# A four-layer graph network: first tiles split inside the aggregation, its loops unrolled, out-degrees moved to a dense stage, and the join of turned halves moved from ScalarE to GpSimd

## The diff under test

On all engines but TensorE, the lists of the first four layers change:

- The high and low parts of the next layer's tiles 0 and 1 are both made inside the aggregation (ScalarE after tiles 5 and 6, VectorE after tiles 5 and 6). The dense stage then makes those of tile i + 2 behind the products of tile i.
- The aggregation loops of ScalarE and VectorE are written out instead of looped, and bn_aggr writes `mv` itself where it wrote `mv_now` and a copy followed.
- The out-degrees go from L1A's aggregation to its dense stage, between `phi` and `hi` of a tile; their scrap output goes to the space of `cstage`.
- The join goes from ScalarE to GpSimd. GpSimd handles tiles 0 and 1 of the next layer during the aggregation, then alternates between parting tile i + 1 and joining tile i.
- SyncE issues the transposes of tiles 0 and 1 ahead of a weight load that they stood behind.

```diff
@@ -114,7 +114,7 @@
     top, _ = place("top", [P, 1], F32)
     top1, _ = place("top1", [1, 1], F32)
 
-    junk, _ = place("junk", [P, NP], BF16, relued_at)
+    junk, _ = place("junk", [P, NP], BF16, cstage_at)
 
     halves, _ = place("halves", [P, 2, 2, D], U16, z_at)
     halvesT, _ = place("halvesT", [P, 2, 2, KF, P], U16, relued_at)
@@ -396,10 +396,11 @@
             rows += [(VSLOT[s], CONVS[s]["bias"], s - 2) for s in (L1B, L2, L3A, L3B)]
             loads = [("w", n) for n in range(2, len(weights))]
             order = [("f", 0), ("f", 1), ("f", 2), ("v", rows[0]), ("v", rows[1])]
-            order += [("t", b) for b in range(NT)] + loads[:1] + [("v", rows[2]), ("s", None)] + loads[1:3]
-            order += [("v", rows[5])] + [("h", (L1A, i)) for i in range(NT)]
-            order += loads[3:4] + [("v", rows[6])] + loads[4:5] + [("h", (L1B, i)) for i in range(NT)]
-            order += loads[5:7] + [("h", (L2, i)) for i in range(NT)]
+            turns = {s: [("h", (s, i)) for i in range(NT)] for s in (L1A, L1B, L2)}
+            order += [("t", b) for b in range(NT)] + loads[:1] + [("v", rows[2]), ("s", None)] + loads[1:2]
+            order += turns[L1A][:2] + loads[2:3] + [("v", rows[5])] + turns[L1A][2:]
+            order += loads[3:4] + turns[L1B][:2] + [("v", rows[6])] + loads[4:5] + turns[L1B][2:]
+            order += loads[5:6] + turns[L2][:2] + loads[6:7] + turns[L2][2:]
             order += [("v", rows[3]), ("v", rows[4]), ("v", rows[7]), ("v", rows[8])] + loads[7:]
             for kind, what in order:
                 if kind == "t":
@@ -414,8 +415,6 @@
                     s, i = what
                     if (s, i) == (L1A, 0):
                         sp.wait_ge(counts_out, NW + 2)
-                    if (s, i) == (L1B, 0):
-                        sp.wait_ge(deg_out_done, NT + 1)
                     sp.wait_ge(parted, nth(s, i))
                     if nth(s, i) > 2:
                         sp.wait_ge(joined, nth(s, i) - 2)
@@ -500,6 +499,8 @@
 
 
                     pool.wait_ge(agg_ready, tile(s, i - 1))
+                    if s == L1A:
+                        pool.wait_ge(deg_out_done, NT + 1)
                     if s == L2:
                         pool.wait_ge(swapped, 32)
                     nc.gpsimd.tensor_copy(stage_of(s, 0), columns(s, i)).then_inc(coarse_set, 1)
@@ -534,7 +535,7 @@
                         nc.gpsimd.tensor_tensor(x[:, bass.ds(i, 1), :], x[:, bass.ds(i, 1), :],
                                                 own[:, bass.ds(i, 1), :], ALU.add).then_inc(x_done, 1)
 
-                def part(i):
+                def halve(s, i):
 
                     if s == L1B:
                         pool.wait_ge(t_done, tile(L1A, i))
@@ -547,30 +548,57 @@
                     nc.gpsimd.tensor_copy(halves[:, i % 2, :, :],
                                           own[:, i, :].bitcast(U16).rearrange("p (f h) -> p h f", h=2)).then_inc(parted, 1)
 
+                def join(s, i):
+
+                    r = i % 2
+                    pool.wait_ge(turned_in[r], 8 * (nth(s, i - r) + 1))
+                    pool.wait_ge(lo_done, tile(s, i - 2))
+                    nc.gpsimd.tensor_copy(
+                        zT[:, r, :, :].rearrange("p k n -> p (k n)").bitcast(U16).rearrange("p (f h) -> p h f", h=2),
+                        halvesT[:, r, :, :, :].rearrange("p h k n -> p h (k n)")).then_inc(joined, 1)
+
                 if s != L0:
-                    for i in range(NT):
-                        part(i)
+                    halve(s, 2)
+                    for i in range(2, NT):
+                        if i + 1 < NT:
+                            halve(s, i + 1)
+                        join(s, i)
                 if s == L2:
                     pool.wait_ge(vec_loaded[BETA], 16)
                 with pool.If(big > 0):
-                    general_columns(0)
-                    add_beta(0)
-                    general_columns(1)
-                    with pool.Fori(1, NT - 2) as i:
-                        add_beta(i)
-                        add_scaled(i - 1)
-                        general_columns(i + 1)
-                    add_beta(NT - 2)
-                    general_columns(NT - 1)
-                    add_beta(NT - 1)
-                if s == L2:
-                    with pool.Else():
+                    if s == L2:
+                        general_columns(0)
+                        add_beta(0)
+                        general_columns(1)
+                        with pool.Fori(1, NT - 2) as i:
+                            add_beta(i)
+                            add_scaled(i - 1)
+                            general_columns(i + 1)
+                        add_beta(NT - 2)
+                        general_columns(NT - 1)
+                        add_beta(NT - 1)
+                    else:
+                        with pool.Fori(0, 5) as i:
+                            general_columns(i)
+                        halve(s + 1, 0)
+                        halve(s + 1, 1)
+                        join(s + 1, 0)
+                        join(s + 1, 1)
+                        with pool.Fori(5, NT) as i:
+                            general_columns(i)
+                with pool.Else():
+                    if s == L2:
                         add_beta(0)
                         with pool.Fori(1, NT - 2) as i:
                             add_beta(i)
                             add_scaled(i - 1)
                         add_beta(NT - 2)
                         add_beta(NT - 1)
+                    else:
+                        halve(s + 1, 0)
+                        halve(s + 1, 1)
+                        join(s + 1, 0)
+                        join(s + 1, 1)
 
             pool.wait_ge(plo_done, tile(L3A, NT - 1))
             for part in (u_hi[0], u_lo[0]):
@@ -707,13 +735,6 @@
                 turned_ = ps[:, h_bank(s, r), :].rearrange("p (k n) -> p k n", k=KF) if s == L0 else zT[:, r, :, :]
                 nc.scalar.activation(hT_hi[:, r, :, :], turned_, ACT.Relu).then_inc(hi_done, 1)
 
-            def join(s, i, r):
-
-                act.wait_ge(turned_in[r], 8 * (nth(s, i - r) + 1))
-                act.wait_ge(lo_done, tile(s, i - 2))
-                nc.scalar.copy(zT[:, r, :, :].rearrange("p k n -> p (k n)").bitcast(U16).rearrange("p (f h) -> p h f", h=2),
-                               halvesT[:, r, :, :, :].rearrange("p h k n -> p h (k n)")).then_inc(joined, 1)
-
             def phi(s, i, r):
 
                 act.wait_ge(p_ready, tile(s, i))
@@ -733,6 +754,13 @@
                 act.wait_ge(sum_done, i + 1)
                 nc.scalar.activation(relued[:, r, :], x[:, bass.ds(i, 1), :], ACT.Relu, scale=rstd[:, bass.ds(i, 1)],
                                      bias=shift_mean[:, bass.ds(i, 1)]).then_inc(relued_done, 1)
+
+            def out_degrees(i):
+
+                act.wait_ge(deg_out_done, i + 1)
+                nc.scalar.activation(junk[:, :].rearrange("p (w o d) -> p w o d", w=NW, o=1),
+                                     countT16[:, :, bass.ds(i, 1), :], ACT.Copy,
+                                     accum_out=deg_out[:, bass.ds(chunk_of(i), 1)]).then_inc(deg_out_done, 1)
 
             def scale_centred(i, r):
 
@@ -922,12 +950,15 @@
                 if s == L0:
                     pass
                 else:
-                    for i in range(NT - 1):
-                        hi(s, i + 1, 1 - i % 2)
-                        if i + 2 < NT:
-                            join(s, i + 2, i % 2)
-                        if i < NT - 2:
-                            phi(s, i, i % 2)
+                    for i in range(NT - 2):
+                        phi(s, i, i % 2)
+                        if s == L1A:
+                            out_degrees(i)
+                        hi(s, i + 2, i % 2)
+                    if s == L1A:
+                        out_degrees(NT - 2)
+                        out_degrees(NT - 1)
+                        act.wait_ge(deg_out_done, NT + 1)
                 if s != L0:
                     phi(s, NT - 2, 0)
                 if big is None:
@@ -939,37 +970,30 @@
                 if s != L0:
                     phi(s, NT - 1, 1)
 
-                def receive(i, r, staged):
+                def receive(i, staged):
 
                     if staged:
-                        stage(s, i + 2, r)
-                    if s == L1A and staged is not None:
-                        out_degrees(i, i + 2)
+                        stage(s, i + 2, i % 2)
                     if s + 1 in NORMED:
                         deviation(NORMED[s + 1], i)
 
-                def out_degrees(i, n):
-
-                        act.wait_ge(deg_out_done, n + 1)
-                        nc.scalar.activation(junk[:, :].rearrange("p (w o d) -> p w o d", w=NW, o=1),
-                                             countT16[:, :, bass.ds(i, 1), :], ACT.Copy,
```

(55 more changed lines are left out.)

## What the kernel has to compute

```python
h = relu(layernorm(x)); x = x + relu(mean_in(h) @ Wl.T + b + h @ Wr.T)          # L0
h = relu(layernorm(x)); t = relu(mean_in(h) @ W1l + b1 + h @ W1r)               # L1A
x = x + mean_in(t) @ W2l + b2 + t @ W2r                                         # L1B
h = relu(layernorm(x)); out = relu(h @ Wself.T + bself + mean_out(h @ Wneigh.T + bneigh))
x = x + layernorm(h + out) * gamma + beta                                       # L2
h = relu(layernorm(x)); x = x + gcn(relu(gcn(h, W1, b1)), W2, b2)               # L3A, L3B
# mean_in(v)[n]: mean of v[src] over edges with dst == n; mean_out: over edges with src == n
```

## Where the time went without the edit

| what | value |
|---|---|
| median of 3 runs | 660.48 us (658.22 to 661.89) |
| the profiled execution's own time / its span | 660.12 us / 658.2 us |
| TensorE (PE) busy | 634.6 us, 96% of the span |
| VectorE (DVE) busy | 375.6 us, 57% |
| ScalarE (ACT) busy | 342.0 us, 52% |
| GpSimd (POOL) busy | 72.0 us, 11% |
| chain that ended last | PE 83%, DVE 9%, issue 3% |
| granted clock over the span | 0.992 |

### One profiled run, no edit

How to read it: one execution, slowest core, us unless ns; L and a number is a source line. 1 busy time by engine, 2 the same in 40 slices (tenths; PEclk the granted TensorE clock), 3 DMA queues, 4 the chain that set the end, 5 groups by cost and what they waited for, 6 DMA issues and landing times.

```text
span 658.2 us, 11055 instructions
## 1 busy us (share of the span) xinstructions
PE 634.6 (96%) x3079; PEld 515.7 (78%) x3080; DVE 375.6 (57%) x883; ACT 342.0 (52%) x658; POOL 72.0 (11%) x74
## 2 busy tenths in 40 slices
PE   5989999999989999999999998999999999999997
PEld 4437777777867888888888886888887998899886
DVE  6998998856775333314333777544898831441222
ACT  4886887635344436645443344444577753554210
POOL 2000000001012100003100111100255070000000
PEclk9999999999998999999999998999999999999999
DMA  6311111149422202024201031321200000000102
GB/s 222 104 21 21 31 30 40 31 121 213 134 42 42 48 16 64 17 77 84 48 16 36 29 96 32 49 48 48 82 0 0 1 2 0 1 1 0 49 17 94
DMA packets 57955, 33.04 MB, mean 50 GB/s; under 512 B 45757, under 2 KB 49653, under 8 KB 57913
## 3 DMA queue, kind: packets, MB, share of 16 engines
q1 hardware_dynamic: 56632, 29.99, 18.2%
q10 hardware_dynamic: 1280, 2.56, 1.1%
HBM read 17.20 MB, written 4.20 MB: 33 GB/s over the span
## 4 chain that ended last, share of the span: by engine, by line
PE 83%; DVE 9%; issue 3%; DVEq 1%; ACT 1%; DMA 1%; ACTq 1%; SPq 0%
PE ps L1576 34%; PE ps L1669 19%; PE ps L1708 13%; PE ps L1734 8%; PE ps L1555 8%; DVE stats L1067 2%; DVE own L1279 1%; DVE src_hot L1095 1%; DMA wstage<-in_L_gnn_W_l 1%; DVE x L1267 1%; PE ps L1569 1%; DVE x L1269 1%; PE ps L1517 1%; DVE mv L1076 1%; ACT nodal L665 1%
## 5 line engine op out<-in xcount | busy, mean ns | idle before, releaser
L1669 PE MATMUL ps<-p_hi,cstage 128*128 128x512 f32 x400 | 156.0, 390 | 0.8 <-ACT cstage L729 0.8
L1669 PE MATMUL ps<-p_lo,cstage 128*128 128x512 f32 x400 | 155.7, 389 | 0.0
L1576 PE MATMUL ps<-w_hi,hT_hi 128*128 128x512 f32 x320 | 127.9, 400 | 7.2 <-DVE hT_lo L1119 6.6
L1576 PE MATMUL ps<-w_hi,hT_lo 128*128 128x512 f32 x320 | 125.9, 393 | 0.0
L1576 PE MATMUL ps<-w_lo,hT_hi 128*128 128x512 f32 x320 | 125.7, 393 | 0.0
L1669 PEld LDWEIGHTS ps<-p_hi,cstage 128*128 128x128 f32 x400 | 75.1, 188 | 17.1 <-issue 1.4
L1669 PEld LDWEIGHTS ps<-p_lo,cstage 128*128 128x128 f32 x400 | 75.1, 188 | 15.5
L1576 PEld LDWEIGHTS ps<-w_hi,hT_hi 128*128 128x128 f32 x320 | 60.9, 190 | 21.3 <-issue 8.7
L547 POOL COPY halves<-own 128x1024 uint16<-128x1024 uint16 x30 | 31.7, 1060 | 393.8 <-DVE own L1108 203.3
L1095 DVE TENSOR_SCALAR src_hot<-iota,nodeT 128x640 bf16<-128x640 f16 x210 | 70.6, 379 | 3.9 <-issue 1.8
L1555 PE MATMUL ps<-src_hot,dst_hot 128*128 128x320 bf16 x420 | 66.9, 306 | 6.0 <-DVE src_hot L1095 3.0
(11 more groups left out here) (155 smaller groups left out, 936.5 us busy)
## 6 DMA issues: line engine op xcount, KB each, us to landing
x<-in_x ACTq DMA_DIRECT2D x1, 2304.0 KB
out_x<-x SPq DMA_DIRECT2D x9, 256.0 KB
wstage<-in_L_gnn_W SPq DMA_DIRECT2D x2, 1024.0 KB, 5.3
swap<-count SPq DMA_DIRECT2D x2, 800.0 KB, 8.5
count<-swap SPq DMA_DIRECT2D x2, 800.0 KB, 8.5
wstage<-in_L_gnn_W_l SPq DMA_DIRECT2D x2, 512.0 KB, 4.1
w_own<-in_L_gnn_W_r SPq DMA_DIRECT2D x1, 1024.0 KB, 11.1
vec<-in_L_gnn_b SPq DMA_DIRECT2D x4, 256.0 KB, 4.8
```

What stands on the lines that cost most here:

```text
L1576: last = nc.tensor.matmul(ps[:, bank, :], a[:, r, k, :], w[:, slot, k, :], start=n == 0, stop=n == len(pairs) - 1)
L1669: last = nc.tensor.matmul(ps[:, AGG + r, :], cstage[:, part, k, :], p_[:, k, :], start=n == 1, stop=n == 2 * len(parts) * NT)
```

## Forecast, written ahead of the run

TensorE was taken to bound the kernel, back to back except for two holes. Closing them saves 6.6 us of waiting plus 1.5 and 1.7 us of slow clock, 9.8 in all: 660.5 - 9.8 gives 650.7 us, range 648.0 to 656.0.

## Measured

The kernel now needs 1.6% less time.

The changed kernel takes 649.59 us (median of 4 runs, 649.08 to 650.10), the kernel before 660.19 (median of 4, 658.22 to 661.89). The ratio is 0.984, with a 95% interval of 0.9812 to 0.9869: 10.6 us less. The profiled execution has a span of 647.9 us, where it was 658.2.

What follows compares the result with a forecast made beforehand.

Steps and rivals of the forecast that it cites:

- 6.6 us of waiting for a first low part: TensorE before the dense stages of L1A and L2: two holes that should both close, taking away 6.6 us.
- the undisturbed measure: L1B's dense stage, entered without a hole: 54.59 us, against 56.13 and 56.31 us behind the holes.
- The slow clock as a price of the hole: Dense stages of L1A and L2: with TensorE never idle, 1.5 and 1.7 us of slow clock go away.
- a little: VectorE's aggregation list: unrolling shortens it slightly, paying for the second low part there; no size given.
- The remedy that the prediction relied on: Next layer's tiles 0 and 1 ready before the aggregation ends, so both holes should close; 9.8 us in all.
- The moved work was free: Dense stage: 1.26 us out-degree sums and a GpSimd join, even at twice 1.36 us, fit a tile's 5.5 us.
- the way to a slower kernel: GpSimd's parting and joining at 7 us a tile: 24 dense tiles lose 36 us, near 687 us; slower 0.03.

## Looking back

### Why the prediction was right, and where a term was mis-sized

**The cause of the gain.** The time fell by 10.6 us (660.19 to 649.59, ratio 0.984, 0.9812 to 0.9869) since TensorE no longer stands idle at the entries of two dense stages, those of L1A and L2, and no longer runs slowly behind them. Two parts of the change close these holes. VectorE's shorter work for a tile alone does nearly all of it (651.18 us with the low parts left at their old places), and the earlier low parts alone do more than half (653.98 us with the old loops); without both, and with the rest of the change kept, the kernel took 660.18 us. The prediction named the holes and priced them: 6.6 us of waiting for a first low part, plus 1.5 and 1.7 us of slow matmuls behind the two holes, 9.8 in all, and 650.7 us. The traces give 6.7 us less for the two aggregations with their holes and 1.7 and 1.9 us less for the dense stages behind them. A further 0.2 us came from the third dense stage (54.59 to 54.40 us), which the prediction had taken as the undisturbed measure; 0.2 us were lost ahead of all this. The slow clock's price is that of the profiled execution; as told below, most executions of the old kernel seem to pay less of it.

**The slow clock as a price of the hole: right, and shown.** The prediction counted 1.5 and 1.7 us for it. With VectorE and ScalarE of the old kernel left as late as they were, and 17 and 10 matmuls that nobody reads put into the holes, the granted clock stayed at 1.00 and the time fell by 2.8 us, from 661.09 to 658.28, both kernels with bounds asserted on loaded values, an addition that all test kernels carry. The dense stage behind the first hole went from 56.26 to 54.49 us. After the unfilled hole before L1A the profile shows a granted clock of 0.50, the 1.2 GHz level, in the first 2 us, and 0.66 in the next, with 5 matmuls in 2 us where 10 run at 2.4 GHz. The Trainium skill's page "TensorE: Matmul & The Clock Gate" (Part 1: The HAM clock gate) says that the clock is gated by how busy the array has been; these rows agree.

**What closed the holes: the step that was mis-sized.** The prediction put the closing down to the first tiles being made inside the aggregation, and said that unrolling shortens VectorE's list "a little". That term was not little. A tile of VectorE's list fell from 4.39 to 3.55 us, against the 4.53 that TensorE needs for its aggregation: 0.51 us for the loops of VectorE and of ScalarE, whose root VectorE waits for, and 0.33 for the copy of the mean, as a run with the copy but plain lists (3.88 us a tile) shows. With the low parts put back at their old places and only the list short, the kernel took 651.18 us and no hole came back. With the low parts moved (both behind tile 7) and the list in true loops with the copy, it took 653.98 us: the holes at the stage borders were closed, but TensorE waited 1.3 us for tile 7's result and 1.0 us for a later low part. With both undone and all the rest of the change kept, it took 660.18 us, ratio 1.0012 (0.9997 to 1.0026), as the kernel before. So order and list overlap: the short list alone saves 9.0 of those 660.18 us, the order alone 6.2. The stretch from the start of L0's aggregation to the end of L2's dense stage leaves out the start of the kernel, where the profiled executions of these kernels differ by up to 2 us. In one profiled execution each it took 313.5 us in the kernel before, 312.0 with both undone (one of its holes had no slow clock behind it), 306.3 with the order alone, 303.8 with the short list alone and 303.0 with the full change. The full change is thus hardly better than the short list alone, by 0.8 us in one trace each. The remedy that the prediction relied on, the order alone, took 3.3 us more than its 650.7 us. That the forecast came so near is in part luck: it owes this to a term that was called small and not sized.

**Why the short list is enough.** In the old kernel VectorE took up tile 8 at 193.37 us, though its aggregation had ended at about 190.3 (149.18, plus 18.43 for tiles 0 to 3, plus 5 x 4.53). It was 3.1 us late. By the same sum it was 2.5 us late at tile 4 (174.59), right behind the splitting of weights in mid-stage, and 3.4 us at tile 6 (184.64), since a copy of GpSimd held up its copy of the mean, as shown below. At 4.39 us a tile against 4.53 the lag goes down by only 0.14 us a tile; at 3.55 it goes down by nearly 1 us a tile. In the run with the short list and the old order VectorE waited for TensorE at tile 8 (190.26, idle 0.46 us), and its low part was done by 194.5, ahead of TensorE's need at 194.75.

**The moved work was free: right for TensorE.** A join on GpSimd takes 1.34 us (1.34 on ScalarE), so what the prediction named as the way to a slower kernel, a join that makes GpSimd slower than a dense tile's 5.5 us, didn't come up. The three dense stages run at 54.40 us each, and the out-degrees between two of ScalarE's steps (1.26 us each, and 0.19 for reading out the sum, which the prediction left out) delay nobody. By itself the moved work brought nothing: with order and list undone and the moved work kept, the kernel took 660.18 us. But all runs with the short list or the new order kept it. Whether they would be as fast with the join left on ScalarE and the out-degrees in L1A's aggregation wasn't tried, and in one execution of the old kernel with the assertions these two held up L1B's first tile by 0.7 us.

### What to carry to other kernels

Where one engine follows another tile by tile, compare its time for a tile with the leader's. A follower whose tile takes 97% of the leader's time (4.39 of 4.53 us) doesn't make up a disturbance within the stage, and one at 78% (3.55) needed no other order at the border here; look at the gaps between its short dependent operations first, as loops and tiny copies sit there. A hole in TensorE of 2.5 to 4 us can cost 1.7 us more in slow matmuls behind it, so closing it is worth more than its length. Two remedies for one hole don't add up: undo each alone before you credit one.

### What the runs showed of the hardware that was not expected

**GpSimd's copies lengthen VectorE's adds, and the other way round.** In the kernel after, the same add of two SBUF operands takes 0.69 us alone and up to 1.54 us beside GpSimd. VectorE and GpSimd around tile 6 of L0's aggregation, two cuts of one timeline:

```profile
183.43 0.74 DVE L1305 SCALAR_TENSOR_TENSOR own<-ps,nodal,own 128x512 f32<-128x512 f32 x1
184.21 1.27 DVE L1290 SCALAR_TENSOR_TENSOR x<-own,x 128x512 f32<-128x512 f32 x1
```

```profile
183.64 1.35 POOL L556 COPY zT<-halvesT 128x1024 uint16<-128x1024 uint16 x1 [9.57 <-DVE hT_lo L1143]
184.90 1.48 POOL L548 COPY halves<-own 128x1024 uint16<-128x1024 uint16 x1
```

The add that starts at 184.21 ends at 185.48, 0.5 us after the join's end at 184.99; GpSimd's next copy takes 1.48 us instead of 1.04. The add that reads PSUM for one input, at 183.43, runs its full 0.74 us beside the join undisturbed. The Trainium skill's page "SBUF — State Buffer" (Who interferes with whom) says that a VectorE instruction with two SBUF inputs contends with a GpSimd instruction that reads SBUF, and that one side then blocks. The rows agree. In the whole of L0's aggregation the ten adds took 8.9 us, where they took 7.3 in the kernel before. It cost no time, as VectorE has slack now. In the old kernel it did cost time, twice ahead of the first hole. VectorE, then GpSimd:

```profile
182.07 0.98 DVE L1076 TENSOR_SCALAR mv<-mv_now 128x2 f32 x1 [0.15 <-DVE mv_now L1072]
...
197.24 1.52 DVE L1119 SCALAR_TENSOR_TENSOR hT_lo<-zT,hT_hi 128x512 fp32r<-128x512 f32 x1
```

```profile
181.99 1.04 POOL L547 COPY halves<-own 128x1024 uint16<-128x1024 uint16 x1 [17.68 <-DMA halvesT<-halves]
...
197.07 1.16 POOL L547 COPY halves<-own 128x1024 uint16<-128x1024 uint16 x1 [11.69 <-DMA halvesT<-halves]
```

The copy of the mean, two numbers a partition, took 0.98 us where it takes 0.17 in the other tiles, and the low part that TensorE waited for took 1.52 us where 0.69 is the rule. Together these are 1.6 us, by estimate of the 4.1 us of that hole; no run took GpSimd's copies away alone.

**A hole isn't always followed by a slow clock.** Holes of 4.07 us (the kernel before), 3.01 us (the same with the assertions) and 2.58 us (both parts undone, ahead of L2) were followed by a granted clock that fell to 0.50 for about 2 us; one of 3.03 us, ahead of L1A in the run with both parts undone, was followed by 1.00. The Trainium skill's page "TensorE: Matmul & The Clock Gate" (Part 1, What's actually happening) says that the gate's observation runs freely and isn't tied to the kernel, which fits these four, but no run here tests it. The 32 executions of the kernel before that went with the experiments agree that it varies: over the whole span the granted clock was 0.991 or 0.992 in 7 of them (660.6 us on average), 0.994 or 0.995 in 20 (659.8 us) and 0.997 in 5 (658.3 us). The profiled execution, with slow matmuls behind both holes, had 0.992, and that of the run with both parts undone, with slow matmuls behind one hole, 0.994. So most executions seem to have had it behind one hole only, which is an estimate from these averages.

**What assertions on loaded values cost isn't settled.** The kernel before took 661.09 us with them and 660.03 us without, ratio 1.0016 (0.9998 to 1.0034), an interval that includes no difference. L0's aggregation started 0.9 us later with them (150.09 against 149.18), but in the other five kernels with the assertions it started at 148.97 to 150.95, and at 149.35 in the changed kernel, which has none.
